# Attention scores and maxima on halves and quarters of the matrix engine, with whole-batch key reads

**Trace summary.** How to read it: one execution, slowest core, us unless ns; L and a number is a source line. 1 busy time by engine, 2 the same in 40 slices (tenths; PEclk the granted TensorE clock), 3 DMA queues, 4 the chain that set the end, 5 groups by cost and what they waited for, 6 DMA issues and landing times. The chain is left out here.

```text
span 1372.9 us, 38201 instructions
## 1 busy us (share of the span) xinstructions
PE 1213.3 (88%) x14090; PEld 851.7 (62%) x14090; DVE 809.6 (59%) x1437; ACT 730.7 (53%) x1343; POOL 443.5 (32%) x499
## 2 busy tenths in 40 slices
PE   4475998999999999999999999999987579999997
PEld 2143666666666666666666666666665366777775
DVE  8563665666666766667666666666727974111115
ACT  2342665666666666666666666666664213333332
POOL 4440333433444334443334433333317521000001
PEclk7697999999999999999999999999998678999999
DMA  5686877787877878778888778887500000000000
GB/s 197 127 208 155 159 145 155 159 169 173 169 157 166 174 178 166 152 158 169 183 160 166 162 152 165 181 164 162 117 26 10 0 1 1 23 24 16 15 16 31
DMA packets 132698, 168.53 MB, mean 123 GB/s; under 512 B 39456, under 2 KB 123296, under 8 KB 132512
## 3 DMA queue, kind: packets, MB, share of 16 engines
q1 hardware_dynamic: 132640, 167.77, 57.8%
HBM read 117.88 MB, written 43.54 MB: 118 GB/s over the span
## 5 line engine op out<-in xcount | busy, mean ns | idle before, releaser
L562 DVE TENSOR_REDUCE mx<-maxps 128x1 f32<-128x802 f32 (+1 forms) x512 | 497.4, 988 | 214.5 <-PE maxps L725 208.2
L526 ACT ACTIVATE probs<-score 128x512 f32<-128x512 f32 (+1 forms) x832 | 451.1, 596 | 260.1 <-PE score L747 256.8
L725 PE MATMUL maxps<-kst,qmax 112*128 112x401 bf16 (+1 forms) x1024 | 253.5, 341 | 78.6 <-DMA kst<-k_scr 55.8
L448 POOL TENSOR_TENSOR krest<-kf,kparts 128x400 f32<-128x400 f32 (+1 forms) x128 | 119.9, 936 | 577.6 <-ACT kparts L502 577.4
L765 PE MATMUL pvps<-probs,v 128*32 128x128 f32 x6656 | 271.4, 281 | 0.1
L747 PEld LDWEIGHTS score<-qsc,kst 112*128 112x128 bf16 (+1 forms) x3328 | 223.4, 100 | 69.7 <-issue 4.1
L747 PE MATMUL score<-qsc,kst 112*128 112x128 bf16 (+1 forms) x3328 | 263.1, 221 | 0.8 <-ACT qsc L508 0.4
L725 PEld LDWEIGHTS maxps<-kst,qmax 112*128 112x128 bf16 x1024 | 87.6, 99 | 176.7 <-issue 113.0
L765 PEld LDWEIGHTS pvps<-probs,v 128*32 128x32 f32 x6656 | 158.0, 110 | 44.2 <-issue 2.1
L1298 ACT ACTIVATE hT<-ps_up 128x512 f32<-128x512 f32 x128 | 76.0, 597 | 139.2 <-PE ps_up L1413 139.1
L1364 DVE SCALAR_TENSOR_TENSOR acc<-ps_dn,swe,acc 128x128 f32<-128x128 f32 x128 | 36.0, 344 | 171.9 <-PE ps_dn L1402 154.3
(11 more groups left out here) (160 smaller groups left out, 739.2 us busy)
## 6 DMA issues: line engine op xcount, KB each, us to landing
kst<-k_scr SPq DMA_DIRECT2D x192, 200.2 KB, 5.6
kst<-k_scr SPq DMA_DIRECT2D x192, 200.0 KB, 5.1
ctxT<-in_ctxT SPq DMA_DIRECT2D x32, 800.5 KB, 7.6
k_scr<-kparts SPq DMA_DIRECT2D x64, 300.4 KB, 7.9
k_scr<-kparts SPq DMA_DIRECT2D x64, 300.0 KB, 3.7
qsc<-qmax SPq DMA_DIRECT2D x64, 96.0 KB, 6.1
kst<-in_mask SPq DMA_DIRECT2D x1, 3202.0 KB, 14.0
qmax<-q_scr SPq DMA_DIRECT2D x192, 16.0 KB, 3.6
```

Source lines behind the costliest of these rows:

```text
L448: nc.gpsimd.tensor_tensor(krest[j % 2][:, 0:w], kf[j % 2][:, 0:w], kparts[:, HI, lo:hi], ALU.subtract)\
L526: nc.scalar.activation(probs[(t + p) % 2][0:n, h * 512:h * 512 + 512], score[h][0:n, :], ACT.Exp).then_inc(exp_done, 1)
L562: nc.vector.tensor_reduce(mx2[:, s // 8, s % 8:s % 8 + 1], maxps[s % 2][:, :, 0:MCH[2 * (s // 8)][1]], AX.XY, ALU.max).then_inc(max_red, 1)
L725: last = nc.tensor.matmul(maxps[s % 2][:, c, 0:w], qmax[p][0:ROWS, pair * P:(pair + 1) * P], kst[kb][0:ROWS, pair, lo:lo + w], start=True, ...
```

**Old kernel.**

| what | value |
|---|---|
| median of 3 runs | 1373.12 us (1372.9 to 1379.39) |
| the profiled execution | 1374.71 us, span 1372.9 us |
| TensorE busy | 1213.3 us (88%), 14090 matmuls |
| VectorE / ScalarE / GpSimd busy | 809.6 / 730.7 / 443.5 us |
| mean granted TensorE clock | 0.944 of full speed |
| DMA | 168.53 MB, 57.8% of 16 engines' span |

**Reference program.**

```python
x = x + xattn(layernorm(x), ctx, ctx, mask)   # x (32,64,128), ctx (32,1601,128): the part changed
x = x + linear_attention(layernorm(x))        # unchanged
x = x + mixture_of_experts(layernorm(x))      # unchanged

def xattn(query, key, value, mask):           # 16 heads of 8
    q, k, v = heads(query @ Wq.T + bq), heads(key @ Wk.T + bk), heads(value @ Wv.T + bv)
    s = einsum('bhqd,bhkd->bhqk', q, k) / sqrt(8)
    s = where(mask, s, 1e-9)                  # the mask of these inputs is all true
    return einsum('bhqk,bhkd->bhqd', softmax(s), v) -> heads joined @ Wo.T + bo
```

**Modification.** Keys and queries lie so that head 0 of a pair has its rows in partitions 0 to 63 and head 1 in 64 to 127, the rows of one product of parts eight partitions apart. Every score matmul takes one head (64 rows, 64 query columns, 128 keys as weights) and writes one of the two banks of a pair; there are two such pairs, used by turns, and one exponential covers both banks. Each maximum step is four matmuls of 64 rows by 64 columns into one pair of banks, which the next step uses again. All queries stay in SBUF (`qc`), and the rows of the maxima are written into them. The keys of a batch are written and read back whole, into one of three buffers; GpSimd also makes the HI part. The weights of the weighted sum have 17 columns in place of 32. The loop over batches is written out in full, and a table gives the place of each piece by its distance from its batch's first tile. The path for other masks is changed alike and is left out here.

```diff
-BASE = (MROWS, 64)
-HALF = [(0, 800), (800, SK)]
+MROW0 = 2
+M_ROWS = ((0, 2), (32, 33), (64, 66), (96, 97))
+VW = 2 * DH + 1
+MISC = {-39: ("k", 0), -35: ("k", 1), -34: ("k", 2), -31: ("k", 3), -20: ("v", 0), -14: ("v", 1), -12: ("v", 2),
+        -11: ("v", 3), -4: ("m", 0), 16: ("o", 0)}
+MAX_AT = {-18: (0,), -17: (1, 2), -16: (3,), -15: (4,), -14: (5,), -13: (6, 7), -12: (8,), -11: (9,), -10: (10,),
+          -9: (11, 12), -8: (13,), -7: (14,), -6: (15,)}
+EVAC_M = {-4: (0, 1), -3: (2, 3)}
+SPLIT_M = -5
+LOADS = {-46: "ctx", -28: "k_write", -26: "k_read"}
+FIRST = -26
+TILES = NB * KT
+LAST = TILES + 4
+def batch_at(pos, off):
+    b = (pos - off) // KT
+    return b if (pos - off) % KT == 0 and 0 <= b < NB else None
+def misc_at(pos):
+    for off, (kind, n) in MISC.items():
+        b = batch_at(pos, off)
+        if b is not None and not (b == 0 and (kind, n) in PRIMED):
+            return kind, b, n
+    return None
+def maxima_at(pos):
+    return [(batch_at(pos, off), step) for off, steps in MAX_AT.items() if batch_at(pos, off) is not None
+            for step in steps]
...
-        score = [psb(f"score{i}") for i in range(2)]
-        maxps = [ctx.enter_context(nc.psum_tensor(f"maxps{i}", [P, 2, 512], F32)) for i in range(2)]
+        score = [ctx.enter_context(nc.psum_tensor(f"score{i}", [P, 2, 512], F32)) for i in range(2)]
+        maxps = ctx.enter_context(nc.psum_tensor("maxps", [P, 2, 512], F32))
...
-        def rows_of(a, j):
-            return slice(BASE[a] + j, BASE[a] + AROWS, 3)
+        def rows_of(j):
+            return slice(MROW0 + j, P, 8)
...
+            def write_k(b, first):
+                if not first:
+                    sp.wait_ge(kst_in, b * 96)
+                sp.wait_ge(k_split, b * 4 + 4)
+                sp.dma_start(k_scr[:, :, :, :, 0:SK].rearrange("s a r p n -> (a r p) s n"),
+                             kparts[:, :, 0:SK]).then_inc(k_scr_in, 16)
+            def read_k(b, buf):
+                sp.wait_ge(k_scr_in, b * 16 + 16)
+                for j, part in enumerate(K_OF_SLOT):
+                    src = k_scr[part, :, :, :, 0:SK].rearrange("a r p n -> (a r) p n")
+                    sp.dma_start(kst[buf][rows_of(j), :, 0:SK], src).then_inc(kst_in, 16)
...
-                pool.memset(kst_flat[n][0:BASE[1], :].bitcast(F32), TWO_ONES).then_inc(ones_in, 1)
+                pool.memset(kst_flat[n][:, :].bitcast(F32), TWO_ONES).then_inc(ones_in, 1)
...
+                nc.gpsimd.tensor_copy(part(HI), f).then_inc(k_chain, 1)
...
+            pool.memset(qc[:, :, :].rearrange("m p q -> m (p q)").bitcast(F32), 0.0).then_inc(qc_zero, 1)
...
-                nc.scalar.activation(kparts[:, HI, lo:hi], bank[:, 0:w], ACT.Identity, bias=bk[:, 0:1])\
...
+                    nc.scalar.activation(probs[tile % NPR][0:n, :],
+                                         score[tile % 2][0:n, :, :].rearrange("k a c -> k (a c)"), ACT.Exp).then_inc(exp_done, 1)
...
-                nc.vector.tensor_reduce(mx2[:, s // 8, s % 8:s % 8 + 1], maxps[s % 2][:, :, 0:MCH[2 * (s // 8)][1]],
-                                        AX.XY, ALU.max).then_inc(max_red, 1)
+                chunk, quad = s // 4, s % 4
+                nc.vector.tensor_reduce(mx2[:, chunk, 2 * quad:2 * quad + 2], maxps[:, :, 0:MCH[chunk][1]],
+                                        AX.X, ALU.max).then_inc(max_red, 1)
...
-                    last = nc.tensor.matmul(maxps[s % 2][:, c, 0:w], qmax[p][0:ROWS, pair * P:(pair + 1) * P],
-                                            kst[kb][0:ROWS, pair, lo:lo + w], start=True, stop=True)
+                for a in range(2):
+                    rows = slice(64 * a, 64 * a + 64)
+                    for side in range(2):
+                        pair = 2 * quad + side
+                        last = nc.tensor.matmul(maxps[64 * side:64 * side + 64, a, 0:w], queries[rows, pair, :],
+                                                kst[buf][rows, pair, lo:lo + w], start=True, stop=True)
                 last.then_inc(max_ready, 1)
...
-                        last = nc.tensor.matmul(score[h][0:n, j * P:(j + 1) * P],
-                                                kst[kb][0:ROWS, pair, t * P:t * P + n],
-                                                qsc[p][0:ROWS, pair * P:(pair + 1) * P],
+                for pair in range(NPAIR):
+                    for a in range(2):
+                        rows = slice(64 * a, 64 * a + 64)
+                        last = nc.tensor.matmul(score[bank][0:n, a, pair * SQ:(pair + 1) * SQ],
+                                                kst[buf][rows, pair, t * P:t * P + n], queries[rows, pair, :],
                                                 start=True, stop=True)
...
+                moving = probs[buf][0:n, :].rearrange("k (a p q) -> k p a q", a=2, q=SQ)
...
-                    last = nc.tensor.matmul(pvps[32 * g:32 * g + PV_W, r * P:(r + 1) * P], v[p][0:n, t, pair, :],
-                                            probs[(t + p) % 2][0:n, pair * P:(pair + 1) * P],
+                    last = nc.tensor.matmul(pvps[32 * g:32 * g + VW, r * P:(r + 1) * P], v[p][0:n, t, pair, :],
+                                            moving[:, pair, :, :],
...
+                for pos in range(FIRST, LAST):
+                    score_tile(pos)
+                    maxima(pos, slice(0, 1))
+                    value_tile(pos - 1)
+                    other(pos)
+                    maxima(pos, slice(1, None))
```

More of the change, by code:

```diff
@@ L108, in store_q @@
         for s, part in enumerate(Q_OF_SLOT):
-            for a in range(2):
-                sp.dma_start(self.room["q_scr"][a, s, :, :, lo:hi].rearrange("r p n -> (r p) n"),
-                             self.q_parts[64 * a:64 * a + 64, part, lo:hi]).then_inc(self.q_stored[0 if first else 1], 16)
+            sp.dma_start(self.room["q_scr"][s, :, :, :, lo:hi].rearrange("a r p n -> (a r p) n"),
+                         self.q_parts[:, part, lo:hi]).then_inc(self.q_stored[0 if first else 1], 16)
     def gpsimd(self, pool):
@@ L219, in all_true, with misc_before @@
         return eng.value_load(self.keep["flag_i"][0:1, 0:1]) == 1
+MISC = {-39: ("k", 0), -35: ("k", 1), -34: ("k", 2), -31: ("k", 3), -20: ("v", 0), -14: ("v", 1), -12: ("v", 2),
[8 more added lines that the diff above has]
+LAST = TILES + 4
+PRIMED = (("k", 0), ("k", 1), ("k", 2), ("k", 3), ("v", 0), ("v", 1))
+def batch_at(pos, off):
[10 more added lines that the diff above has]
+            for step in steps]
+def misc_before(pos):
+    for back in range(pos - 1, FIRST - 1, -1):
+        if misc_at(back):
+            return misc_at(back)
+    return "v", 0, 1
 def cross_attention(nc, keep, drams, w, late_in):
@@ L239, in cross_attention @@
         kst = [k[:, :].rearrange("r (a n) -> r a n", a=NPAIR) for k in kst_flat]
[L240 to L245, removed]
+        qc = sb("qc", [P, NPAIR, TOK], BF16)
@@ L246, in cross_attention @@
+        qe = sb("qe", [P, NPAIR, SQ], BF16)
+        v = [sb(f"v{i}", [P, KT, NPAIR, VW], F32) for i in range(2)]
+        probs4 = sb("probs", [P, NPR * NPAIR * P], F32)
+        probs = [probs4[:, i * NPAIR * P:(i + 1) * NPAIR * P] for i in range(NPR)]
+        mx2 = sb("mx2", [P, 4, NPAIR], F32)
         mx = sb("mx", [P, NPAIR], F32)
         mrest = sb("mrest", [P, NPAIR], F32)
-        mparts = sb("mparts", [P, NPAIR, MROWS], BF16)
+        mparts = sb("mparts", [P, 4, 2, 64], BF16)
         oT = sb("oT", [P, 2 * P], F32)
@@ L301, in evacuated @@
             elif kind == "m":
-                eng.wait_ge(mrow_evac, b * 2 + (n + 1))
+                eng.wait_ge(mrow_evac, b + 1)
             else:
                 eng.wait_ge(att_done, b * 2 + 2)
[L306 to L323, removed]
         def batches(eng, body):
@@ L331, in batches, with queries_of @@
                 body(r * 2 + 1, r, 1, None)
-        def rows_of(a, j):
-            return slice(BASE[a] + j, BASE[a] + AROWS, 3)
+        def rows_of(j):
+            return slice(MROW0 + j, P, 8)
+        def queries_of(b):
+            return qc[:, :, b * SQ:(b + 1) * SQ]
         def sync_program(sp):
[L338 to L367, removed]
@@ new lines, in load_ctx, with load_qc @@
+            def load_ctx(b, buf):
+                sp.dma_start(ctxT[buf][:, :], ctx_d[b, :, :]).then_inc(ctx_in[buf], 16)
+            def load_qc(first):
+                lo, hi = (0, 512) if first else (512, TOK)
+                sp.wait_ge(query.q_stored[0 if first else 1], NSLOT * 16)
+                for j in range(NSLOT):
+                    src = q_scr[j, :, :, :, lo:hi].rearrange("a r p n -> (a r) p n")
+                    sp.dma_start(qc[rows_of(j), :, lo:hi], src).then_inc(q_in, 16)
@@ new lines, in load_qe @@
+            def load_qe(b):
+                for j in range(NSLOT):
+                    src = q_scr[j].rearrange("a r p n -> (a r) p n")[:, :, bass.ds(b * SQ, SQ)]
+                    sp.dma_start(qe[rows_of(j), :, :], src).then_inc(qe_in, 16)
```

(184 more changed lines are left out.)

324 lines of the change are left out of this document (119 added, 205 removed).

**Forecast.** The prediction took TensorE to bound the kernel in the steady state. A net 3 us a batch over 32 batches saves 96 us and the start costs 12: 1373 - 96 + 12 gives 1289 us, range 1225 to 1345.

**After the run.** Slower: a run takes 25.1% more time than it did.

The kernel took 1718.6 us (median; 1710.43 to 1725.19) against 1373.01 us before (median of four runs): ratio 1.2512, 95% interval 1.2432 to 1.2593. It is slower by a quarter, and outside the range forecast.

A forecast was written before the change was run, and what follows sets the result against it.

The forecast's parts named there:

- A single pair of maximum banks, charged at 0.9 us a batch: Maximum steps on TensorE: waiting for the 0.99 us reduction before, plus keys arriving in one piece, costs 0.9 us a batch.
- TensorE's own work bounds the kernel: Steady state: TensorE bounds the kernel, 240.6 us busy of 250; little of its remaining idle time has another cause.
- Smaller matmuls on different row halves overlap: Scores and maxima on TensorE: sixteen half-size score matmuls take 0.45 us, against eight at 0.61; four quadrant maxima overlap.
- 3.9 for scores, maxima and maximum rows: TensorE savings per batch: 2 us on scores, 1.6 us on maxima, 0.3 us on one group of maximum rows.
- The feared opposite: Row halves do not overlap: scores about 0.9 us each, maxima double, 9 us a batch more, about 1660 us; slower 0.14.
- The start at 12 us: Before the steady state: the pool's extra fills and the longer fill of a chain of unbuffered maxima cost some 12 us.
- the 28.3 us of the prediction: Kernel before, steady state: a batch takes 28.3 us, from the 65-key tile coming round every 28.28 us.

**Why the prediction was wrong.**

**Main cause.** TensorE stood waiting for maximum reductions, 9.9 us of every 39.4 us batch. Two things make that wait together: all maximum steps use one pair of banks, so a step cannot start before the reduction of the step before; and VectorE's program puts the copy of projected values, the copy of the output and its normalisation ahead of the slot's first reduction, while TensorE's program issues that slot's maximum before the matmuls that those copies need. So VectorE sits idle with a finished maximum in front of it (1.69 us in the slot at 718 us of the trace), and TensorE, which takes its work in program order, stands at the next one: that slot took 3.69 us, where the bare loop of maximum and reduction takes 1.46 us (from 716.85 to 718.31 us). Moving one reduction ahead of the copies in VectorE's program, and nothing else, brought 1718.6 us down to 1425.5; giving the maxima two pairs of banks, at the cost of one of the scores' pairs, brought it to 1447.9; both together gave 1434.2, so either breaks the chain and they do not add.

**A single pair of maximum banks, charged at 0.9 us a batch.** This is the step that failed. The prediction named the wait of each step for the reduction before it, but its size was a guess: 9.9 us a batch measured, eleven times as much. With it fell the premise that TensorE's own work bounds the kernel: it was busy for 75% of the steady stretch, against 95% before. The charge is less than one of the sixteen reductions of 0.99 us in a batch, so it took nearly all of them as hidden; I did not lay the two programs side by side to see what stands ahead of the reduction. The old kernel with one pair of maximum banks, its two programs in the same order, pays 4.3 us a batch and takes 1478.3 us; even that is nearly five times my charge. The charge was to cover keys that arrive in one piece as well; they cost nothing: no wait for keys is left in the steady stretch, where before there were 1.3 us a batch.

**The clock.** The prediction took every duration at full clock. With the waits, the mean granted clock over the steady stretch fell from 0.99 to 0.85; the trace has two levels, full and half (2.4 and 1.2 GHz), so some 30% of the stretch was at half. Around a fall (at 449.3 us by the trace's clock record) TensorE's timeline reads:
```profile
421.38 0.94 PE L728 MATMUL misc<-ctxT,wk 128*128 128x401 f32 x2
...
446.98 0.36 PE L750 MATMUL maxps<-kst,qc 64*64 64x401 bf16 x4 [1.34 <-DVE mx L602]
...
449.55 0.55 PE L750 MATMUL maxps<-kst,qc 64*64 64x401 bf16 x4 [0.94 <-DVE mx L602]
...
459.75 1.71 PE L728 MATMUL misc<-ctxT,wk 128*128 128x401 f32 x2
```
Two long waits stand ahead of the fall, and behind it the same key projection takes 1.71 us in place of 0.94. With each score matmul issued twice the clock rose to 0.91 and the kernel got shorter, 1683.8 us; with VectorE reordered it was 0.98. So the low clock came with these waits and went with them, but the sum of idle time alone does not set it: the old kernel with one pair of maximum banks waited 66 us in 500 and kept 0.99. The price can be estimated: TensorE was busy 29.5 us a batch in the change and 25.6 with VectorE reordered, for the same matmuls, so about 3.8 us a batch went to the clock besides the 9.9 us of waits. No run held the clock apart from the waits.

**Smaller matmuls on different row halves overlap: right.** Sixteen score matmuls took 0.41 us at full clock (0.45 forecast, eight took 0.61 before) and four quadrant maxima 0.36. Once the wait was mended, TensorE was busy 25.6 us a batch against 27.8 before, 2.1 us saved where I had summed 3.9 for scores, maxima and maximum rows. The feared opposite, no overlap and about 1660 us, gives a time near the result by the wrong mechanism (and its 9 us a batch more are not the sum of its two terms at the durations given, 3.8 us for scores and 8.0 for maxima). The Trainium skill, TensorEngine Tiling (Array Packing), Key Properties, says that different tiles can load weights and multiply in parallel; the trace agrees: the 64-column score matmuls start in pairs, one on each row half, 3 to 4 ns apart, and a pair follows every 29 ns, where the 128-column ones before started one every 55 ns.

**The start at 12 us: too little.** The first score began 42.8 us later; the 16 reductions of 0.99 us that were given as the ground come to 15.8 us by themselves. The trace shows GpSimd waiting 24.9 us for the stored queries before it may fill the other two key buffers, where the query parts now live, then filling them for 11.1 us, with the key splits of the next batches behind that; and the first maxima, alone on TensorE, going round their loop at 1.65 us a step:
```profile
71.62 11.13 POOL L458 MEMSET kst<- 128x6528 f32 x2 [24.88 <-DMA q_scr<-kst]
```
No run took these apart. With VectorE reordered this is nearly all that is left of the loss: +44.0 us ahead of the first score, +5.1 between first and last.

**Why the mended kernel still did not gain.** With VectorE reordered a batch takes 30.0 us, no less than the 29.1 before (the 28.3 us of the prediction were one interval, not the mean): the 2.1 us that TensorE saves go to the waits for reductions that remain (3.0 us a batch, the loop of matmul and reduction) and to stops of 1.3 us a batch in which it waits for no semaphore. In the three runs with the waits mended, 53 of 54 such stops end 2.5 to 3.2 us after a 16 KB transfer of instructions starts and come at the same place, give or take one, in every 256 of TensorE's instructions (weight loads counted): they are waits for instructions, by these two marks. A loop that is written out is needed for such transfers here (the old kernel's loop makes none in the steady stretch), but it is not enough: the old kernel with its loop written out makes 51 and shows no such stop. It takes 1396.0 us, ratio 1.0169 [1.0120, 1.0219], with waits for keys of 2.0 us a batch in place of 1.3. The change as it was makes 52 and shows none either. Those two issue 26 of TensorE's instructions a microsecond and the three mended ones 34, but with every score matmul issued twice it is 38 and there are 7 stops in 500 us; what decides stays open.

**What to carry to other kernels.**

When a step loses its second buffer, do not charge the length of the consumer's instruction: write down, for the two engines, what each program has between its producer and its consumer, and look for an item on the consumer's side that waits for something that the producer issues later. If an engine is idle while finished work lies before it, reorder its program first; that cost no memory here and undid 293 of 346 us. The Trainium skill, Perfetto Trace Analysis, Optimizing Tensor Performance, Matmuls, says that independent groups should rotate through different PSUM banks so that evacuation overlaps the next group; the runs agree (1447.9 us with a second pair against 1718.6 without), and add that the order of the evacuating engine was worth as much (1425.5 us).

**What was not expected of the hardware.**

- More matmuls made the kernel faster: doubling the score matmuls took 1718.6 to 1683.8 us, with the granted clock at 0.91 in place of 0.85 over the same stretch, where TensorE idled 99.9 us in place of 126.1.
- In a program written out in full TensorE stopped for up to 3.7 us, mostly inside a group of matmuls and 1024 of its instructions apart; 53 of the 54 stops in the three mended runs ended 2.5 to 3.2 us after the start of a 16 KB transfer of instructions. The kernel before, in its loop, made no such transfer in the same 500 us.
- A stop that the profile puts under "issue" can be a wait after all: with the old kernel's loop written out, the 16 stops of that name each ended 0.09 us after a key read had landed.
- Sixteen 64-row matmuls on two row halves, each 190 ns from start to end, span 0.41 us together: they start in pairs 3 to 4 ns apart, a pair every 29 ns, about 15 ns from one start to the next on average.
